# First layer without barriers between its stages, and a new place for the turn of the quantised rows, the low parts and the gate/up pairs

**Profile.** One profiled execution on the slowest core, in us unless ns is written; L12 is line 12 of the kernel. 1 busy time (PEld: TensorE's weight loads), 2 busy tenths in 40 slices (PEclk: granted clock), 3 DMA queues, 4 the chain that ended last, 5 costly groups with the idle time before them and its releaser, 6 DMA issues. The chain is left out here.

```text
span 1386.3 us, 35685 instructions
## 1 busy us (share of the span) xinstructions
PE 1154.6 (83%) x14369; PEld 696.2 (50%) x14369; DVE 860.1 (62%) x2181; ACT 805.9 (58%) x1337; POOL 224.7 (16%) x238
## 2 busy tenths in 40 slices
PE   6539979377888988889895488999999999999986
PEld 5326767222233333333333245666666666666665
DVE  6771131324676868677576616777777777777785
ACT  1203334078777778677682135766666667676774
POOL 3006200102011120102101001212121212121221
PEclk9999999688898989899897589999999999999999
DMA  9301301000000000000000023322222222222220
GB/s 268 89 0 40 82 19 32 17 1 15 1 15 11 4 14 0 14 8 7 15 1 15 0 48 87 71 67 67 67 66 67 68 68 68 67 67 67 67 54 8
DMA packets 179553, 60.46 MB, mean 44 GB/s; under 512 B 145256, under 2 KB 176338, under 8 KB 179408
## 3 DMA queue, kind: packets, MB, share of 16 engines
q1 hardware_dynamic: 177360, 54.71, 16.0%
q0 software_dynamic: 2048, 3.71, 0.9%
HBM read 33.30 MB, written 25.56 MB: 42 GB/s over the span
## 5 line engine op out<-in xcount | busy, mean ns | idle before, releaser
L970 ACT ACTIVATE probs<-ps 128x1024 f32<-128x1024 f32 x256 | 252.6, 1029 | 23.9 <-PE ps L808 23.6
L822 PE MATMUL ps<-probs,v_aug 128*32 128x512 f32 x1024 | 148.7, 655 | 1.4 <-ACT probs L970 1.4
L1571 POOL TENSOR_TENSOR att<-att,att_mem 128x512 f32<-128x512 f32 x56 | 71.6, 1278 | 383.8 <-DVE att_mem L1635 383.8
L808 PE MATMUL ps<-qk_t 32*128 32x512 f16 x512 | 100.1, 412 | 24.8 <-ACT probs L970 22.6
L500 ACT ACTIVATE x<-ps,b_t 128x512 f32<-128x512 f32 (+2 forms) x88 | 50.3, 585 | 100.3 <-PE ps L446 99.1
L808 PEld LDWEIGHTS ps<-qk_t 32*128 32x128 f16 x512 | 23.3, 92 | 157.9 <-ACT probs L970 85.7
L1518 ACT ACTIVATE att_t<-ps 64x256 f32<-64x256 f32 x256 | 96.1, 375 | 10.0 <-PE ps L1434 5.3
L1523 ACT ACTIVATE prob<-prob 128x512 f32<-128x512 f32 x64 | 40.4, 631 | 82.4 <-DVE prob L1607 82.4
L1344 PE MATMUL ps<-xn_t_all,wq_t 128*64 128x256 f32 x512 | 70.3, 396 | 8.8 <-ACT att_t L1518 3.6
L1535 ACT ACTIVATE sk<-ps 128x512 f32<-128x512 f32 x64 | 38.2, 597 | 67.6 <-PE ps L1363 67.2
L1603 DVE TENSOR_REDUCE smax<-ps 128x8 f32<-128x512 f32 x64 | 44.2, 690 | 51.3 <-PE ps L1357 50.6
(11 more groups left out here) (272 smaller groups left out, 2424.0 us busy)
## 6 DMA issues: line engine op xcount, KB each, us to landing
vd<-v_stage SPq DMA_DIRECT2D x256, 64.0 KB, 2.0
v_rows<-vd SPq DMA_DIRECT2D x256, 64.0 KB
xs<-zeros SPq DMA_DIRECT2D x1, 2240.0 KB, 10.5
rows<-xs SPq DMA_DIRECT2D x7, 320.0 KB, 4.8
ys<-rows SPq DMA_DIRECT2D x7, 320.0 KB, 2.5
x<-in_L_attn_x SPq DMA_DIRECT2D x8, 256.0 KB, 4.8
x_b<-in_L_attn_x SPq DMA_DIRECT2D x8, 256.0 KB, 2.8
out<-x_all SPq DMA_DIRECT2D x32, 64.0 KB, 1.9
```

The lines of the kernel that those rows point to most:

```text
L808: mm = pe.matmul(bank[2 * (m % 2) + k], qk_t[rows_j, g, 1, kb * P:(kb + 1) * P], qk_t[rows_j, g, 0, :], start=True, stop=True)
L822: mm = pe.matmul(bank[4][32 * j:32 * j + 32, :], v_aug[:, kb, g * HG + j, :], probs0[:, (m - 1 + j // 2) % 4, j % 2 * TOK:(j % 2 + 1) * TO ...
L970: act.activation(probs0[:, m % 4, :], ps[:, 2 * (m % 2):2 * (m % 2) + 2, :].rearrange("p a n -> p (a n)"), ACT.Exp, scale=SCALE0).then_inc ...
L1571: g.tensor_tensor(att[:, m % 2], att[:, m % 2], att_mem[:], ALU.add).then_inc(a.att_done, 1)
```

**Old kernel.**

- median of 3 runs: 1382.83 us (1380.56 to 1383.62)
- the profiled execution: 1387.98 us, its span 1386.3 us
- PE (TensorE matmul) busy: 1154.6 us, 83%
- DVE (VectorE) busy: 860.1 us, 62%
- ACT (ScalarE) busy: 805.9 us, 58%
- POOL (GpSimd) busy: 224.7 us, 16%
- exponentials, L970, 256 of 128x1024: 252.6 us busy, 1029 ns each, 23.9 us idle before them
- granted TensorE clock, mean: 0.927 of full speed

**Task.**

```python
xn = _layernorm(x)                     # x: 8 batches x 512 rows x 128
s = _L0_attn_ref(xn, ...)              # 16 heads of 8; q and k normed to length 1; softmax over 512 keys
g = _silu(_L0_ffn_ref(xn, ...))        # routed experts, 8 of them
x = x + s * g
xn = _layernorm(x)
s = _L1_attn_ref(xn, ...)              # 16 heads of 64, segments of 64 rows, a memory carried along
g = _silu(_L1_ffn_ref(xn, ...))        # blockwise FP4 quantised gate, up and down products
x = x + s * g
...
def fp4_linear(x, w):
    xq = fp4_quant_dequant(x)
    wq = fp4_quant_dequant(w)
    return jnp.einsum('bsk,nk->bsn', xq, wq)
gate = fp4_linear(x, w_gate)
y = fp4_linear(x, w_up)
h = jax.nn.silu(gate) * y
return fp4_linear(h, w_down)
```

**Change tried.** The 11 stages are unrolled in one block for each engine, and no barrier stands between them. The semaphores are never cleared inside the layer: every wait adds what the earlier stages have counted (`was`, worked out by `counts`). Waits that the barrier made needless are added (buffers and banks of the stage before). The transposes of the quantised rows and ScalarE's copy of them (`xq_turned`, `xq_t`) go from step 31 and the end of a stage to steps 1 and 2 of the next. The second high part goes from step 29 to 28, the copy of `xn1_t_all` from step 28 to 29, and the second low part and a normalisation go ahead of the rounding of `xq`. The gate/up pairs go from steps 2, 4, 6, 8 to 3, 5, 6, 8; their tanh stays at 4, 6, 7, 10. The reset of the gathers' DMA semaphore goes from each stage to the end.

```diff
-        GATE_UP_AT = (2, 4, 6, 8)
+        GATE_UP_AT = (3, 5, 6, 8)
         GATE_TANH_AT = (4, 6, 7, 10)
...
+        STAGES = ((0, False, None, None), (1, True, None, None), (2, True, 0, None),
+                  *((b + 3, True, b + 1, b) for b in range(BATCH - 3)),
+                  (None, True, BATCH - 2, BATCH - 3), (None, False, BATCH - 1, BATCH - 2), (None, False, None, BATCH - 1))
+
+        def counts(stages):
+
+            n = sum(nxt is not None for nxt, _, _, _ in stages)
+            a = sum(attn for _, attn, _, _ in stages)
+            p = sum(prev is not None for _, _, prev, _ in stages)
+            q = sum(prev2 is not None for _, _, _, prev2 in stages)
+            return Counts(
+                xn_in=n, stats_b=TT * n, moments_b=TT * n, var_b=n, rstd_b=n, h0_done=TT * n, h0_turned=n, h0_t_done=n,
...
+        def wait_above(eng, done, n):
+            if n > 0:
+                eng.wait_ge(done, n)
...
             def gate_up(pe, i):
 
-                if i == 0 and attn:
-                    pe.wait_ge(s.qk_kept_act, 1)
-                    pe.wait_ge(s.qk_kept_dve, 2)
+                if i == 0:
+                    pe.wait_ge(s.xq_t_done, was.xq_t_done + 1)
+                    if attn:
+                        pe.wait_ge(s.qk_kept_dve, was.qk_kept_dve + 2)
                 if i:
-                    pe.wait_ge(s.h_done, i)
+                    pe.wait_ge(s.h_done, was.h_done + i)
...
+            if attn:
+                pe.wait_ge(s.low_done, was.low_done)
+                pe.wait_ge(s.high_done, was.high_done)
+                wait_above(pe, s.on_done, was.on_done)
+                turn_qk(pe, 0)
+                wait_above(pe, s.ffn_done, was.ffn_done)
+                pe.wait_ge(s.qkv_kept, was.qkv_kept)
+                turn_qk(pe, 1)
+                wait_above(pe, s.exp_done, was.exp_done)
+                scores(pe, 0)
+                scores(pe, 1)
+                wait_above(pe, s.xn1_t_done, was.xn1_t_done)
+                turn_qk(pe, 2)
+                wait_above(pe, s.o_kept, was.o_kept)
+                turn_qk(pe, 3)
...
+                if m == 1 and prev2 is not None:
+                    pe.wait_ge(s.xq_done, was.xq_done)
+                    if attn:
+                        pe.wait_ge(s.qk_kept_act, was.qk_kept_act + 1)
+                    for i in range(TT):
+                        mm = pe.transpose(bank[6][:, i * P:(i + 1) * P], xq[:, i * P:(i + 1) * P], ident[:])
+                    mm.then_inc(s.xq_turned, 1)
...
-                        if m == 31 and prev is not None:
-                            pe.wait_ge(s.xq_done, 10)
-                            if prev2 is not None:
-                                pe.wait_ge(s.ffn_done, 1)
-                            elif nxt is not None:
-                                pe.wait_ge(s.qkv_kept, 2 * TT)
-                            for i in range(TT):
-                                mm = pe.transpose(bank[6][:, i * P:(i + 1) * P], xq[:, i * P:(i + 1) * P], ident[:])
-                            mm.then_inc(s.xq_turned, 1)
...
+                if m == 2 and prev2 is not None:
+                    act.wait_ge(s.xq_turned, was.xq_turned + 1)
+                    act.activation(xq_t[:], bank[6], ACT.Copy).then_inc(s.xq_t_done, 1)
...
-                        if m in (27, 29) and nxt is not None:
-
-                            a = (m - 27) // 2
-                            act.wait_ge(s.scaled, 1)
...
+                if m in (27, 28) and nxt is not None:
+
+                    a = m - 27
+                    act.wait_ge(s.scaled, was.scaled + 1)
...
-                    if prev is not None:
-                        act.wait_ge(s.xq_turned, 1)
-                        act.activation(xq_t[:], bank[6], ACT.Copy).then_inc(s.xq_t_done, 1)
...
-                    low_part(0)
-                    if prev is not None:
-                        quantise_round(v, xq[:], xq_p[:], qscale_x[:], s.xq_done)
-                    low_part(1)
-                    if attn:
-                        norm_o(v, 2, before + 2)
-            nc.all_engine_barrier(sems_to_clear=s_range)
-
-        stage(0, False, None, None)
-        stage(1, True, None, None)
-        stage(2, True, 0, None)
-        with nc.Fori(0, BATCH - 3) as b:
-            stage(b + 3, True, b + 1, b)
-        stage(None, True, BATCH - 2, BATCH - 3)
-        stage(None, False, BATCH - 1, BATCH - 2)
-        stage(None, False, None, BATCH - 1)
...
+            low_part(0)
+            if attn:
+                norm_o(v, 2, before + 2)
+            low_part(1)
+            if prev is not None:
+                quantise_round(v, xq[:], xq_p[:], qscale_x[:], s.xq_done, was.xq_done + 5)
...
+        with nc.Block() as block:
...
+            @block.tensor
+            def _(pe):
+                for k, what in enumerate(STAGES):
+                    tensor_stage(pe, counts(STAGES[:k]), *what)
...
+            @block.gpsimd
+            def _(g):
+                for k, what in enumerate(STAGES):
+                    gpsimd_stage(g, counts(STAGES[:k]), *what)
+                g.wait_ge(s.gathered, 16 * TT * BATCH)
+                g.dma_reset(range(s.gathered.num, s.gathered.num + 1))
...
+        nc.all_engine_barrier(sems_to_clear=s_range)
```

More of the change, by code:

```diff
@@ L785, in stage, with sync_stage, tensor_stage @@
+        def wait_above(eng, done, n):
+            if n > 0:
+                eng.wait_ge(done, n)
+        def sync_stage(sp, was, nxt, attn, prev, prev2):
+            before = 1 if prev is not None else 0
+            if prev is not None:
+                wait_above(sp, s.x1_done, was.x1_done)
+                sp.dma_start(x_b[:], x_rows[bass.ds(prev, 1)].rearrange("b p a d -> p (b a) d")).then_inc(s.x_in, 16)
+        def tensor_stage(pe, was, nxt, attn, prev, prev2):
             before = 1 if prev is not None else 0
@@ L836, in gate_up @@
                 mm.then_inc(s.gu_done, 1)
+            if attn:
[13 more added lines that the diff above has]
+                turn_qk(pe, 3)
+            else:
+                wait_above(pe, s.o_kept, was.o_kept)
+                wait_above(pe, s.on_done, was.on_done)
+                wait_above(pe, s.xn1_t_done, was.xn1_t_done)
+                wait_above(pe, s.ffn_done, was.ffn_done)
@@ new lines, in tensor_stage @@
+            for m in range(STEPS):
+                if attn and m + 2 < STEPS:
+                    scores(pe, m + 2)
+                if attn and m in VALUES_FIRST:
+                    values(pe, m)
+                if m == 0 and prev is not None:
+                    turn_o(pe, GROUPS0 - 1)
+                if m == 1 and prev2 is not None:
[5 more added lines that the diff above has]
+                    mm.then_inc(s.xq_turned, 1)
+                if m == 12 and prev is not None:
+                    pe.wait_ge(s.on_done, was.on_done + 1)
+                    if prev2 is not None:
+                        pe.wait_ge(s.h_done, was.h_done + TT)
+                    elif attn:
+                        pe.wait_ge(s.qk_kept_dve, was.qk_kept_dve + 2)
+                    for i in range(TT):
+                        mm = pe.transpose(bank[7][:, i * P:(i + 1) * P], on[:, i, :], ident[:])
+                    mm.then_inc(s.on_turned, 1)
+                if m == 12 and nxt is not None:
+                    if prev2 is not None:
+                        pe.wait_ge(s.h_done, was.h_done + TT)
+                    elif attn:
+                        pe.wait_ge(s.qk_kept_act, was.qk_kept_act + 1)
+                    for i in range(TT):
+                        pe.wait_ge(s.h0_done, was.h0_done + i + 1)
+                        mm = pe.transpose(bank[6][:, i * P:(i + 1) * P], h0[:, i, :], ident[:])
+                    mm.then_inc(s.h0_turned, 1)
+                if m == 14 and prev is not None:
+                    pe.wait_ge(s.on_t_done, was.on_t_done + 1)
+                    for i in range(TT):
+                        mm = pe.matmul(bank[7][:, i * P:(i + 1) * P], on_t[:, i * P:(i + 1) * P], out_t[:],
+                                       start=True, stop=True)
+                    mm.then_inc(s.proj_done, 1)
+                if m in QKV_AT and nxt is not None:
+                    i = QKV_AT.index(m)
+                    pe.wait_ge(s.h0_t_done, was.h0_t_done + 1)
+                    if i:
+                        pe.wait_ge(s.qkv_kept, was.qkv_kept + 2 * i)
+                    pe.matmul(bank[6][:, 0:3 * DIM], h0_t[:, i * P:(i + 1) * P], qkv_t[:],
+                              start=True, stop=True).then_inc(s.qkv_done, 1)
+                if m % 8 == 2 and m >= 8 and attn:
+                    g = m // 8 - 1
+                    pe.wait_ge(s.o_kept, was.o_kept + g + 1)
+                    if before + g:
+                        pe.wait_ge(s.on_done, was.on_done + before + g)
+                    turn_o(pe, g)
+                if m in GATE_UP_AT and prev2 is not None:
+                    gate_up(pe, GATE_UP_AT.index(m))
```

(170 more changed lines are left out.)

396 lines of the change are left out of this document (98 added, 298 removed).

**Predicted.** ScalarE's 32 exponentials per attention stage, stopped by the barrier at each stage's end, were taken as the bound. 21 us at 7 boundaries, 2 us at the others and perhaps 2 us of clock made 25 us: 1358 us, range 1345 to 1370.

**Outcome.** The kernel now needs 1.8% less time.

The changed kernel takes 1357.98 us (median of 4 runs, 1355.01 to 1359.26) against 1382.34 us before (4 runs). The ratio is 0.9822, 95% interval 0.9802 to 0.9842: 24.4 us less. The profiled execution has a span of 1357.5 us against 1386.3 us, 28.8 us less. The profiled execution of before was 5 to 6 us above its own median, that of after 1.3 us, so sums over the two traces come out a little larger than the measured gain.

The account below looks back on a forecast made before the run.

Parts of the forecast that it names:

- The sign: Whole kernel: faster by over 0.2% at chance 0.93, within 0.2% at 0.03, slower at 0.04.
- the mechanism at the boundary: Between attention stages: without the barrier VectorE ends last; TensorE has turned the first group by then, VectorE copies it at once.
- the sum: Whole kernel: 25 us gained from boundaries between attention stages, other boundaries and TensorE's clock, giving 1358 us.
- the cost of the moves: Inside an attention stage: ScalarE's 0.60 us copy among the exponentials and gate/up pairs nearer their tanh cost 1 us in all.
- the clock: TensorE behind a boundary, granted clock 0.66: a shorter pause may keep some clock, perhaps 2 us more over the layer.
- the pauses: At 7 boundaries between attention stages: first exponential about 4 us sooner, 3 us net each, 21 us.
- the outer boundaries: Into the first attention stage and the last three: about 1 us each less the later turn's cost, 2 us in sum.
- The chance of 0.04 for a slower kernel: Whole kernel: the prediction's chance that the change makes it slower, 0.04, against 0.93 for faster by over 0.2%.

**Why the prediction was right.**

The forecast was 1358 us in a range of 1345 to 1370; measured were 1357.98 us against 1382.34 us before. The sign, the mechanism at the boundary and the sum hold. Two of the terms behind the sum, the cost of the moves and the clock, were off by a factor of two and more; the pauses and the outer boundaries gave less than forecast. These errors cancelled, so that the forecast met the median to the microsecond is luck.

**The main cause is the barrier's removal, and within the noise it is all of the gain.** With the barriers put back and everything else of the change kept, the kernel took 1380.8 us, the time of before (ratio 0.9996, 0.9972 to 1.0019). With the barriers gone and no work moved it took 1355.8 us (ratio 0.9831, 0.9789 to 0.9873), the time of the full change. The moves of the rounding, the low part, the turn and the gate/up pairs, taken together, are worth nothing that can be measured. With the barriers gone and nothing moved, the traces show where the time went: the seven pauses between attention stages fell from 57.7 to 44.0 us, because work of the next stage no longer waits for the last engine of this one, and the exponentials of the eight stages, first to last, from 385.5 to 367.8 us, with TensorE's clock at 1.00 in all of them but the first (0.94).

**The pause of the exponentials, forecast to shrink by about 4 us a boundary: held at a full boundary.** From the end of a stage's last exponential to the next stage's first it was 7.65 us and became 3.39 us, 4.3 us less. The forecast had VectorE end last, 2.2 us behind the last exponential, with TensorE's turn of q and k done by then. So it was: VectorE's rounding ends at 544.01 us, 2.2 us behind it, and its copy of the turned q and k starts with it, at 543.93. TensorE was ahead of it by only about 0.4 us (an estimate: its turn began at 542.86, and in the kernel before the copy followed the start of the turn by 0.66). With the second low part put back behind the rounding, and ScalarE's second high part to its old step, but the rest of the change kept, the turn had to wait for VectorE and VectorE then for the turn, a full boundary's pause grew by 1.6 us, and the kernel took 1368.5 us. Undoing this part of the moves alone costs more than undoing all of them. Over the seven boundaries the pauses shrank by 24.4 us in the traces, against the 28 that 7 times 4 makes. The first boundary gave only 0.2 us of it, the last 2.9.

**What the moves cost inside a stage, forecast at 1 us: it was 2.1 us.** This is the first mis-sized term. The forecast took off 1 us for ScalarE's copy of the turned rows and the later gate/up pairs. At full clock the 32 exponentials of a full stage (all four batches at work) took 48.3 us from the first start to the last without the moves and 50.4 us with them. About a third of it is the later gate/up pairs: with these alone put back the stretch was 49.6 us, and ScalarE's idle time before their tanh 3.1 us instead of 4.2 (2.5 before the change). The rest is put down to the turn of the quantised rows, 0.6 us of it as the copy that now stands among the exponentials; no run moved it alone, but putting back VectorE's order and the high part left the stretch at 50.1 to 50.5 us. Against this, the moves shorten the pause by 2.0 us (4.4 us instead of 6.4, start to start), which is why they come out at nothing.

**TensorE's clock, forecast to be worth 2 us over the layer: it was worth more, 6 us by a timed run and up to 18 us by the traces.** This is the second mis-sized term. The forecast let the shorter pause keep some of the clock. Before, the granted clock over the first 12 us of the five full stages was 0.98, 0.61, 0.88, 0.58 and 0.96, and over the whole of their exponentials 0.99, 0.91, 0.97, 0.90 and 0.96. These took 48.5, 51.8, 48.8, 51.8 and 50.3 us: the lower the clock over the whole, the longer the stage (over the first 12 us alone that does not hold for the last). Without barriers and with the same order of work, the exponentials of each full stage ran at a clock of 1.00 and took 48.3 us; over the whole layer the times from a stage's first exponential to its last fell in sum from 385.5 to 367.8 us. With the barriers kept and TensorE's idle time at the boundary filled with 16 transposes that nothing reads, the kernel took 1373.9 us against 1379.8 us on the same chip (ratio 0.9956, 0.9942 to 0.9970), net of what got longer elsewhere, and that sum fell to 372.3 us. How much of the remaining difference is the clock as well, and how much the barrier's other effects, was not separated. The profiled execution of before was also slower than its median, so its trace overstates this term. Idle times of TensorE of nearly the same length at the boundary did not cost the same each time: behind the five full stages of the kernel before they were 1.97 and 2.0 to 2.1 us, and the clock over the 12 us behind them was 0.61, 0.88, 0.58, 0.96 and 0.57.

**The other boundaries, forecast at 2 us in sum: they gave 1.0 us** in the traces, all of it ahead of the first exponential (31.5 to 30.5 us from the pipeline's start). Behind the last exponential it was 78.3 us to the second layer's first product before and after. There the barriers' removal gave 3.1 us (75.2 us with nothing moved), and the moves, the later turn of the rows among them, took it back.

**The chance of 0.04 for a slower kernel did not come about.** ScalarE did wait longer for the gate/up pairs, by 1.7 us in a full stage (4.2 against 2.5 us, 1.1 us of it from their place); and the clock over the first 12 us of the full stages rose, from between 0.58 and 0.98 to 1.00.

The sum was right because the terms left out of size stand on different sides: the moves cost about 1 us more in each of the full stages, the pauses gave some 4 us less than 28 in all, the outer boundaries 1 us less, and the clock gave back in the traces some 3 us more than these together, which includes that the profiled execution of before was 5 to 6 us above its own median. A range of 25 us was wide enough to hold that, but the place of the gain inside the stages was not foreseen.

**What to carry to other kernels.**

Where a pipeline of stages repeats, count the pause at each barrier and read the granted TensorE clock behind it: here the same instructions took 48.3 us at full clock and 51.8 us where it was 0.90 or 0.91 over the stage. Take the barrier away first and measure that alone; moves that fill its place may cost inside the stage what they give at its end, as here 2.1 against 2.0 us. Such moves can also hang together: with VectorE's order alone put back, and the turn of the rows left where the change has it, the kernel here was 10.5 us slower. The five full stages of the kernel before have the same instructions in the same order and took 48.5, 51.8, 48.8, 51.8 and 50.3 us at a clock of 0.99, 0.91, 0.97, 0.90 and 0.96; that difference between repetitions is what pointed to the clock here.

**What the runs showed of the hardware that was not expected.**

The barrier of all engines took 1.43 us from the last engine's end to TensorE's start where it also cleared the semaphores inside the hardware loop, 1.02 us at the first boundary between attention stages of the kernel before, which lies outside the loop (329.73 to 330.75), and 0.8 us in an unrolled kernel without clearing. Behind the five full stages of the kernel before, two idle times of TensorE at the boundary, 1.97 and 2.0 to 2.1 us with its last values between them, went along with a clock of 0.57 to 0.96 over the first 12 us behind it; with 0.95 and 1.3 to 1.45 us in the records at the same places it was 1.00 behind each of the five. Without barriers a single idle time of 1.98 us at the rounding still took the clock to 0.53 for some 3 us, but it was back at 1.00 as the next exponentials began. Sixteen transposes a stage that do no useful work made the kernel with barriers 0.44% faster.
